# Fewer waits, merged semaphores and another order of the calls on every engine

**Trace summary.** How to read it: one execution, slowest core, us unless ns; L and a number is a source line. 1 busy time by engine, 2 the same in 40 slices (tenths; PEclk the granted TensorE clock), 3 DMA queues, 4 the chain that set the end, 5 groups by cost and what they waited for, 6 DMA issues and landing times.

```text
span 200.0 us, 3774 instructions; the slowest of 8 cores (196.9 to 200.0 us)
## 1 busy us (share of the span) xinstructions
PE 187.4 (94%) x1116; PEld 148.7 (74%) x1116; DVE 155.3 (78%) x445; ACT 128.3 (64%) x308; POOL 91.5 (46%) x124
## 2 busy tenths in 40 slices
PE   7799999999999999999999978999999999697990
PEld 3456968776778875877799945888887699696880
DVE  3279799969798788999857975457749999985983
ACT  2277977993589967996666146922567756954440
POOL 4054588577681665599499316700005535200000
PEclk9999999999999999999998799978999999999997
DMA  4489992000000000000000000000000000000000
GB/s 81 148 218 303 277 308 96 2 3 0 2 0 3 0 0 2 5 0 0 0 3 0 0 5 0 2 0 5 0 0 0 0 3 0 2 3 0 0 0 26
DMA packets 3706, 7.49 MB, mean 37 GB/s; under 512 B 1507, under 2 KB 1763, under 8 KB 3559
## 3 DMA queue, kind: packets, MB, share of 16 engines
q1 hardware_dynamic: 3687, 7.26, 12.8%
HBM read 7.12 MB, written 0.13 MB: 36 GB/s over the span
## 4 chain that ended last, share of the span: by engine, by line
PE 61%; DVE 14%; ACT 10%; issue 9%; DMA 3%; POOL 1%; SPq 1%; DVEq 0%; ACTq 0%; POOLq 0%
PE p_y L601 6%; PE turn L548 4%; PE p_diff L571 4%; PE p_out L623 4%; PE p_ds L605 3%; PE p_y L594 3%; DMA cst<-in_cst 3%; DVE run L1785 2%; PE turn L722 2%; PE p_gt L666 2%; PE turn L709 2%; DVE acc L1553 2%; PE turn L666 2%; PE p_diff L767 2%; ACT w L1263 2%
## 5 line engine op out<-in xcount | busy, mean ns | idle before, releaser
L336 POOL TENSOR_TENSOR mt<-gm,L 128x512 f32<-128x512 f32 x16 | 20.4, 1275 | 14.2 <-DVE gm L1563 11.4
L1553 DVE SCALAR_TENSOR_TENSOR acc<-turn,par,acc 128x511 f32<-128x511 f32 (+2 forms) x36 | 25.4, 741 | 0.8 <-ACT acc L1116 0.6
L395 POOL TENSOR_TENSOR w<-run,w 128x512 f32<-128x512 f32 x8 | 10.9, 1357 | 32.5 <-DVE run L1785 32.5
L310 POOL TENSOR_TENSOR st<-a,cst 128x512 f32<-128x512 f32 x16 | 17.5, 1102 | 16.1 <-DVE a L1537 13.4
L1161 ACT ACT_TABLE_LOAD x16 | 20.5, 1283 | 0.3
L571 PE MATMUL p_diff<-st,cst 128*128 128x512 f32 x32 | 16.6, 599 | 0.0
L601 PE MATMUL p_y<-xdt,mt 128*128 128x64 f32 x128 | 16.1, 269 | 0.0
L601 PEld LDWEIGHTS p_y<-xdt,mt 128*128 128x128 f32 x128 | 15.5, 192 | 0.1
L548 PE MATMUL turn<-u,win 128*128 128x512 f32 x24 | 12.1, 601 | 0.0
L345 POOL TENSOR_TENSOR xdec<-xdt,decay 128x256 f32<-128x256 f32 x16 | 11.0, 685 | 2.2 <-DVE btok L1568 1.7
L623 PEld LDWEIGHTS p_out<-wout,yT 128*128 128x128 f32 x64 | 9.2, 200 | 3.0 <-ACT yT L1183 1.9
(11 more groups left out here) (291 smaller groups left out, 539.2 us busy)
## 6 DMA issues: line engine op xcount, KB each, us to landing
watt<-in_watt SPq DMA_DIRECT2D x1, 1536.0 KB
win<-in_win SPq DMA_DIRECT2D x2, 322.0 KB, 5.3
x<-in_x SPq DMA_DIRECT2D x2, 256.0 KB, 4.5
wvn<-in_wvn SPq DMA_DIRECT2D x1, 512.0 KB
wo<-in_wo SPq DMA_DIRECT2D x1, 512.0 KB
gproj<-in_gproj SPq DMA_DIRECT2D x1, 512.0 KB
uproj<-in_uproj SPq DMA_DIRECT2D x1, 512.0 KB
dproj<-in_dproj SPq DMA_DIRECT2D x1, 512.0 KB
```

The lines of the kernel that those rows point to most:

```text
L310: v.tensor_tensor(st[g % 2][:, :, :], a[n % 2][:, c, :].unsqueeze(2).broadcast_to([P, NH, Q]), tri.unsqueeze(1).broadcast_to([P, NH, Q]), ...
L336: v.tensor_tensor(mt[g % 2][:, :, :], gm[g % 2][:, :].unsqueeze(1).broadcast_to([P, NH, Q]), L[g % 2][:, :, :], ALU.mult).then_inc(mt_read ...
L1553: v.scalar_tensor_tensor(acc[:, j, late:], turns[XBANK[i]][:, 0:TT - late], par[:, l, w:w + 1], acc[:, j, late:], ALU.mult, ALU.add).then_ ...
```

**Timings so far.**

| what | before |
|---|---|
| time, median of 3 runs | 219.72 us (219.63 to 219.83) |
| span of the profiled execution, slowest core | 200.0 us (the 8 cores: 196.9 to 200.0) |
| mean granted TensorE clock, dies 0 and 1 | 0.992, 0.992 |
| PE busy | 187.4 us (94%) |
| DVE busy | 155.3 us (78%) |
| ACT busy | 128.3 us (64%) |
| POOL busy | 91.5 us (46%) |
| instructions | 3774 |

**Computes.**

```python
x = L0_attn_x                                        # (2, 1024, 128)
x = layernorm(x + mamba_2_layers(x))                 # the bulk of the time
x = layernorm(x + ternary_ffn(x))
x = layernorm(x + rwkv_attention(x))                 # exp, cumulative sums, gate
x = layernorm(x + mixture_of_16_experts(x))

# one of the two Mamba layers
u = layernorm(h) * ln_w + ln_b
z, xBC, dt = split(u @ in_w.T)
dt = softplus(dt + dt_bias)
xBC = silu(causal_conv4(xBC) + conv_b);  xh, B, C = split(xBC)
state_t = exp(dt_t * A) * state_(t-1) + dt_t * x_t B_t;   y_t = state_t C_t + D * x_t
y = y * silu(z);  y = y * rsqrt(mean(y*y) + eps) * rms_w
h = h + y @ out_w.T
```

**Change tried.** Three things are done at once. Waits that another wait already covers are dropped, or are kept only at the first call that needs them; where two are left, their order is sometimes turned. Some semaphores are merged: `lss_ready` into `r2_ready`, `lden_ready` into `inv_ready`, `keep_set` into `rows_set`, `moe_step` into `att_step`. And the calls in the lists of TensorE, ScalarE, VectorE and GpSimd stand in another order; 27 calls of `stay_warm` are taken out and 27 put in. The core of the diff, by engine:

```diff
 # TensorE
 def chunk_front(g):
+    at(pe, gt_free, g)
+    if c == 0:
+        pe.wait_ge(silu_step, 3 * (n + 1))
     if g == 0:
         pe.wait_ge(rows_set, 6)
-    at(pe, silu_step, 3 * (n + 1))
-    at(pe, gt_free, g)
 def chunk_back(g):
     at(pe, yg_ready, g)
-    at(pe, xsd_ready, 2 * (n + 1))
+    if c == 0:
+        pe.wait_ge(xsd_ready, 2 * (n + 1))
...
+    at(pe, mt_ready, g + 1)
     at(pe, gt_free, g + 1)
-    at(pe, mt_ready, g + 1)
...
-    at(pe, state_ready, g)
     at(pe, xdec_ready, g + 1)
+    if first(g):
+        at(pe, state_ready, g)
 def turn_y(g):
+    at(pe, h_ready, g)
     at(pe, yg_ready, g + 1)
-    at(pe, h_ready, g)
 # TensorE's list, the start
 project_dt(0)
-project_x(0, 0)
+stay_warm(p_out)
 project_x(0, 2)
-stay_warm(p_out)
-project_x(0, 1)
-differences(0)
 stay_warm(p_out)
 stay_warm(p_out)
 stay_warm(p_out)
+project_x(0, 1)
+project_x(0, 0)
+differences(0)
 stay_warm(p_out)
+sums(0)
 differences(1)
 stay_warm(p_out)
-sums(0)
+turn_in(1)
+stay_warm(p_out)
+differences(2)
+stay_warm(p_out)
+project_z(0, 0)
+project_z(0, 1)
 stay_warm(p_out)
 stay_warm(p_out)
-differences(2)
-project_z(0, 0)
-project_z(0, 1)
-turn_in(1)
-stay_warm(p_out)
 chunk_front(0)
-stay_warm(p_out)
 project_dt(1)
 # VectorE
 def convolution(n, i, k):
...
-    at(dve, s_par, 32)
 def chunk_front(g):
-    if g == 0:
-        dve.wait_ge(s_cst, 16)
     at(dve, gt_full, g + 1)
-    at(dve, mt_ready, g - 1)
+    at(dve, ds_full, g - 1)
     v.tensor_tensor(gm[b][:, :], p_g, tri, ALU.mult).then_inc(gm_ready, 1)
-    at(dve, y_full, g - 1)
-    at(dve, xdec_ready, g - 1)
     v.tensor_tensor(xdt[b][:, :, :], p_xtok.rearrange("p (h e) -> p h e", h=NH), heads(dt[k][:, c, :]), ALU.mult)
-    at(dve, ds_full, g - 1)
     v.tensor_copy(btok[b][:, 0:DS], p_btok[:, 0:DS]).then_inc(gt_free, 1)
 # VectorE's list, the start
 stats(0)
 normed(0)
+stats(1)
 softplus_in(0)
+normed(1)
 softplus_out(0)
-stats(1)
-convolution(0, 0, 0)
 convolution(0, 2, 0)
...
 convolution(0, 1, 2)
-normed(1)
-magnitudes()
 chunk_front(0)
 # ScalarE
 def gated_rstd(g):
...
-    f(lss[:, g:g + 1], ss[:, g:g + 1], ACT.Ln, bias=eps[:, :], scale=1.0 / DI).then_inc(lss_ready, 1)
-    act.wait_ge(lss_ready, g + 1)
+    f(lss[:, g:g + 1], ss[:, g:g + 1], ACT.Ln, bias=eps[:, :], scale=1.0 / DI).then_inc(r2_ready, 1)
+    act.wait_ge(r2_ready, 2 * g + 1)
 # GpSimd
 def masked(g):
     at(pool, gm_ready, g + 1)
     at(pool, L_ready, g + 1)
-    at(pool, y_full, g - 1)
 def decayed(g):
     at(pool, gt_free, g + 1)
-    at(pool, decay_ready, n + 1)
-    at(pool, ds_full, g - 1)
+    if c == 0:
+        pool.wait_ge(decay_ready, n + 1)
```

More of the change, by code:

```diff
@@ L424, in _ @@
             steps(3)
+            gated_wout(0)
             carried_taps(0)
+            gated_wout(1)
+            decayed(0)
             masked(0)
-            decayed(0)
             masked(1)
             fade(1)
+            decayed(1)
             steps(4)
-            decayed(1)
-            gated_wout(0)
+            steps(5)
             masked(2)
             decayed(2)
-            steps(5)
-            gated_wout(1)
+            masked(3)
+            steps(6)
             fade(2)
             fade(3)
-            masked(3)
             decayed(3)
-            masked(4)
             decayed(4)
             fade(4)
+            masked(4)
             decayed(5)
-            steps(6)
+            masked(5)
+            fade(5)
             steps(7)
-            masked(5)
+            fade(6)
             masked(6)
-            add_input(0)
[L450 to L455, removed]
+            decayed(6)
+            steps(8)
+            decayed(7)
+            fade(7)
+            steps(9)
+            add_input(0)
             masked(7)
             steps(10)
-            fade(7)
+            steps(11)
+            carried_taps(1)
             masked(8)
             decayed(8)
-            carried_taps(1)
             masked(9)
+            decayed(9)
             fade(9)
-            decayed(9)
+            masked(10)
+            add_input(1)
             decayed(10)
-            steps(11)
             fade(10)
-            masked(10)
+            decayed(11)
             steps(12)
-            decayed(11)
             masked(11)
@@ L497, in _ @@
             hidden_sum(1)
+            ffn_input(1)
+            make_late()
             join_own(0)
@@ L620, in project_out @@
                 at(pe, yT_ready, g + 1)
-                at(pe, prep_ready, 2 * (g // NK + 1))
+                if first(g):
+                    pe.wait_ge(prep_ready, 2 * (g // NK + 1))
                 for i in range(2):
@@ L645, in ffn_up @@
             def ffn_up(t, b_):
[L647 to L652, removed]
                 if b_ >= 2:
                     pe.wait_ge(hid_ready, t * FB + b_ - 1)
+                else:
+                    pe.wait_ge(xlo_ready, t + 1)
+                if b_ == 0:
+                    if t:
+                        after_mamba(pe)
+                    else:
+                        pe.wait_ge(up_tern, 1)
+                        pe.wait_ge(z_read, 2 * M)
                 w = up_t[:, b_ * P:(b_ + 1) * P]
@@ L728, in own_block @@
                 k, n = f_ % 2, slice(f_ * P, (f_ + 1) * P)
[L729 to L734, removed]
+                if f_ == 0:
+                    pe.wait_ge(own_mix_ready, 3)
+                    pe.wait_ge(hlss_ready, 2 * NT)
+                    pe.wait_ge(hid_ready, NT * FB)
+                    pe.wait_ge(vt_ready, NPREV)
                 at(pe, prods_ready, f_ - 1)
@@ L801, in experts_out @@
                               stop=(j == NPR - 1), skip_group_check=True)
-                last.then_inc(moe_step, 1)
+                last.then_inc(att_step, 1)
             warm_up()
@@ L868, in _ @@
             project_x(2, 2)
-            turn_y(4)
+            chunk_back(6)
             project_x(2, 1)
-            chunk_back(6)
+            turn_y(5)
             project_x(2, 0)
-            project_out(4)
             differences(8)
             sums(2)
-            turn_y(5)
+            project_out(5)
+            differences(9)
+            mean_weight(1)
             chunk_back(7)
-            project_out(5)
+            turn_y(6)
             project_z(2, 0)
-            turn_y(6)
@@ L958, in _ @@
             ffn_up(1, 1)
-            values_turn(0)
+            ffn_up(1, 2)
+            ffn_down(1, 0)
+            ffn_up(1, 3)
             stay_warm(flat4(p_diff), G)
-            ffn_up(1, 2)
-            ffn_up(1, 3)
-            ffn_down(1, 0)
             ffn_down(1, 1)
+            stay_warm(flat4(p_diff), G)
             ffn_down(1, 2)
+            ffn_down(1, 3)
             ffn_sums(1, 0)
+            ffn_sums(1, 1)
             keys(1, 1)
-            ffn_sums(1, 1)
-            ffn_down(1, 3)
+            stay_warm(flat4(p_diff), G)
             gather(0, 0)
+            keys(2, 0)
             stay_warm(flat4(p_diff), G)
             gather(0, 1)
-            keys(2, 0)
+            keys(2, 1)
+            x2_turn(1)
             gather(1, 0)
-            x2_turn(1)
-            keys(2, 1)
             gather(1, 1)
@@ L979, in _ @@
             values_turn(1)
-            gather(2, 1)
             keys(3, 0)
             own_block(0)
+            own_decay(0)
             own_block(1)
-            own_decay(0)
-            gather(3, 0)
-            keys(3, 1)
+            gather(2, 1)
             own_decay(1)
             own_block(2)
-            keys(4, 0)
+            keys(3, 1)
             own_decay(2)
             own_block(3)
+            keys(4, 0)
+            own_decay(3)
             keys(4, 1)
-            own_decay(3)
             own_block(4)
+            own_block(5)
+            own_decay(4)
+            gather(3, 0)
+            gather(3, 1)
+            own_decay(5)
             keys(5, 0)
-            own_decay(4)
-            own_block(5)
+            own_block(6)
             keys(5, 1)
-            own_decay(5)
-            own_block(6)
-            gather(3, 1)
+            own_block(7)
             own_decay(6)
             gather(4, 0)
-            own_block(7)
             gather(4, 1)
             gather(5, 0)
+            gather(5, 1)
             own_decay(7)
-            gather(5, 1)
+            stay_warm(turns[1])
+            stay_warm(turns[1])
+            stay_warm(turns[1])
+            stay_warm(turns[1])
+            stay_warm(turns[1])
+            stay_warm(turns[1])
+            stay_warm(turns[1])
+            att_start()
             stay_warm(turns[1])
@@ L1288, in _ @@
             rstd(0)
+            affine(0)
+            rstd(1)
+            softplus(0)
             rates()
-            affine(0)
-            softplus(0)
-            leave(0, 0)
             leave(0, 2)
             leave(0, 1)
+            leave(0, 0)
             between(0)
-            rstd(1)
+            decays(0)
             between(1)
-            decays(0)
             tables("silu")
@@ L1303, in _ @@
```

(131 more changed lines are left out.)

318 lines of the change are left out of this document (154 added, 164 removed).

**Forecast.** The prediction took a string of small TensorE operations to bound most of the span, with VectorE setting the path in the first stage; gains from issue and a few waits summed to 2.1 us: 219.72 - 2.1 = 217.6 us, range 214.6 to 220.2.

**Outcome.** The kernel now needs 9.3% less time.

The kernel after took 199.03 us (median of 4 runs, 198.63 to 200.78) against 219.75 us (4 runs, 219.63 to 219.83) for the kernel before: ratio 0.9072, 95% interval 0.898 to 0.9164. That is 20.7 us, while the profiled span of the slowest core only went from 200.0 to 197.1 us. The number 219.75 can't be understood without one thing: in part of the executions of the kernel before, TensorE of two or more cores has a mean granted clock of only 0.85 to 0.86 of full speed, and those executions take 217.9 to 219.7 us against 199.4 to 203.3 us for the others. Beside each other in later runs on one chip, and without such executions, the kernel after took 198.79 us and the kernel before 200.61 us (medians of 4 and of 9 runs): ratio 0.9909, interval 0.9889 to 0.9928.

What follows compares the result with a forecast made beforehand.

Steps and rivals of the forecast that it cites:

- the last one: Final step for the whole kernel: 219.72 us less 2.1 us of gains gives 217.6 us.
- the 2.1 us of the sum: Total gain forecast on the path, from chunk fronts and backs, convolutions, second-tile moments and other thinned waits: 2.1 us.
- The base of the sum: Measured time of the kernel before, 219.72 us, from which the forecast gains were subtracted.
- the warming products as neutral: On TensorE, as many warming products are put in as taken out, so no gain was counted for them.
- delay in TensorE's list: In-order TensorE: a product ahead of a ready one stops both; ten 0.3 us stops give 220.6 us; slower: chance 0.20.
- The thinned waits, forecast 1.9 us: Dropped waits: 1.2 us at chunk fronts and backs, 0.6 us at convolutions, 0.1 us on ScalarE and VectorE.
- The 0.6 us for the convolutions: First stage, VectorE: every convolution loses a wait, saving 0.6 us of 1.4 us in three issue gaps.
- The stops ahead of a chunk's front: TensorE's weight loads there: 7 issue stops, 2.4 us; half, 1.2 us, counted, as much for backs, half of 2.4 hidden.
- The transposes of y: TensorE's weight loads ahead of them: 10 issue stops, 3.5 us; they lose no wait, so nothing was counted.
- The order, forecast 0.2 us: New order of calls: work moves between gaps already small; only the second tile's moments counted, 0.2 us.
- 0.2 us for the moments: Second tile's moments, 0.78 us, move ahead of the first step sizes into VectorE's wait for TensorE; 0.2 us counted.

**Why the prediction was wrong.**

The prediction said 217.6 us, 214.6 to 220.2; the measured time was 199.03 us. The direction was right, but the reason for nearly all of the gain was not in it. The failed step is the last one: 2.1 us were taken off 219.72 us, as if each execution of the kernel before took that long for its own work, and the effect of the new order on TensorE's clock was put at nothing. Without that effect the change is worth 1.8 us, close to the 2.1 us of the sum. That is luck in part: as told below, of its terms one measured nothing, and the others didn't come as forecast.

**The base of the sum.** The table before the change showed a time of 219.72 us beside a profiled span of 200.0 us. The text beside that table put the 19.7 us between them down to the start and end of the launch and said that the two are not compared, and the prediction left them unasked. They should have been compared. With the kernel after, and with the kernel before run again, each execution takes 1.8 us more than its longest span (200.15 against 198.4 us, 199.27 against 197.5 us). So 17.9 us of the 219.72 us were inside the spans of the timed executions and absent from the profiled one. The main cause of the measured outcome is that TensorE's granted clock no longer falls: in 15 of 65 later executions of the kernel before, two or four of the eight cores had a mean clock of 0.85 to 0.86 and the time was 217.9 to 219.7 us; the kernel after, in 8 executions, had no core under 0.99 and took 198.6 to 200.8 us. For the four executions of before that the first comparison used, no clocks are kept; that all four had the fall is inferred from their times, 219.63 to 219.83 us. By this, 18.9 of the 20.7 us are this fall, and 1.8 us all the rest. The 20.7 us are the gain only where the kernel before has the fall in most executions: 4 of 4 in the first comparison, 15 of 65 later.

**What keeps the clock up.** It is the new order, not the waits: the new lists with the old waits ran 200.1 to 201.6 us in 10 of 10 executions, the old lists with the thinned waits 218.9 to 219.6 us in 13 of 18. The thinned waits with the old lists had the fall more often than the kernel before. The effect of the order sits in the opening: with the thinned waits and only the first projections, copies and convolutions in the new order, 0 of 10 had it. The part of ScalarE and VectorE alone did it too (0 of 10), the part of TensorE alone nearly (1 of 11), and putting TensorE's part back in the kernel after did not bring the fall back (0 of 4). The prediction counted the warming products as neutral because 27 leave and 27 come; and it named delay in TensorE's list as the way in which the new order could matter, never the clock. The Trainium skill, page "TensorE: Matmul & The Clock Gate", Part 1, names a peak-current limiter that takes a whole die to 13/16 of the clock once three of its cores run dense matmuls, and holds it while the load lasts. The level agrees (0.81 here). The extent does not: cores 4 and 5 had it while cores 6 and 7 of the same die stayed at 0.996 to 1.00, and it was lifted by 174 us with TensorE still busy. The measurement decides: here it goes by pairs of cores.

**The thinned waits, forecast 1.9 us.** With the waits thinned and the order old, the executions without the fall gained 1.0 us (5 executions, ratio 0.995), half of what was forecast. With the order new, the same thinning took the time from 200.54 to 198.79 us (ratios of 0.9998 and 0.9909 beside the kernel before), 1.8 us. So what a dropped wait is worth depended on the order around it. The 0.6 us for the convolutions rested on a misreading: the three pieces of issue among them, 0.42, 0.50 and 0.50 us, were taken for gaps, but VectorE is busy through all three. The nine convolutions took 6.35 us before, 6.35 us on every core with the waits alone thinned (to 0.01 us), and 6.63 us with the new order: this term measured nothing. The stops ahead of a chunk's front, of which half of 2.4 us was to go, fell from 2.4 to 1.7 us with the thinned waits alone, but the waits of the same loads for other engines grew, and all stops there went from 4.0 to 4.3 us; only with the new order did they fall, to 2.3 us. The transposes of y, on which nothing was counted because no wait goes, gave more. The kernel before, core 3, one of five cores with the same 5.0 us, and then the kernel with the waits alone thinned (us in total, times, longest us):

```profile
PEld p_out L614 <- issue: 5.0, 11, 1.4
```

```profile
PEld p_out L622 <- issue: 1.8, 7, 0.3
```

With the waits for other engines, all stops ahead of these transposes went from 7.2 to 4.6 us on a typical core, with the lists of calls untouched. Their two waits changed places; other waits went in the same step, so that the turning did it is likely and not shown.

**The order, forecast 0.2 us.** The new order with the old waits gave 200.54 us, ratio 0.9998: nothing. With the thinned waits in place it gave 0.8 us more (0.9909 against 0.995). Two effects lie in it. With the old waits the median core got slower by it, 198.2 us against 197.3 us (medians over the executions without the fall), and the slowest stayed at 198.8 us; with both parts the median core has 196.4 us and the slowest 197.1 us. So the order brings the slowest core nearer to the others, whatever it does to a typical core. A likely cause of the spread can be seen. In the kernel before, single cores drop to half clock, 1.2 instead of 2.4 GHz, for some us in the middle, and the time is that of the slowest core. The profile of before, core 0 (with the drop) and then core 3 (without); the columns are the window and its length, the busy time of TensorE, its weight load, VectorE, ScalarE and GpSimd with the number of instructions, TensorE's granted clock, the DMA share and GB/s:

```profile
106.00:108.00 2.00, 1.72 (x18) 1.67 (x16) 1.97 (x6) 1.01 (x6) 2.00 (x3) 1.00 0.00 0
108.00:110.00 2.00, 2.00 (x15) 2.00 (x15) 0.74 (x2) 1.21 (x5) 2.00 (x3) 0.73 0.00 0
110.00:112.00 2.00, 2.00 (x10) 1.91 (x10) 1.91 (x6) 0.00 (x0) 1.73 (x3) 0.50 0.00 0
112.00:114.00 2.00, 2.00 (x16) 1.70 (x15) 1.86 (x10) 0.50 (x2) 0.00 (x0) 0.92 0.00 0
```

```profile
106.00:108.00 2.00, 1.70 (x16) 1.66 (x16) 0.88 (x4) 1.11 (x5) 2.00 (x3) 1.00 0.00 0
108.00:110.00 2.00, 2.00 (x19) 1.90 (x18) 1.78 (x4) 0.11 (x1) 2.00 (x4) 1.00 0.00 0
110.00:112.00 2.00, 1.37 (x9) 0.89 (x8) 1.97 (x13) 0.00 (x0) 0.55 (x1) 1.00 0.00 0
```

TensorE's timeline of core 0 around the drop, and the same work on core 3:

```profile
106.30 0.95 PE L675 MATMUL turn<-cst,hsq 128*128 128x1 f32 x8
107.53 0.41 PE L614 MATMUL p_out<-cst,yg 128*128 128x128 f32 x2 [0.28 <-DVE s L1607]
107.78 0.95 PE L675 MATMUL turn<-cst,hsq 128*128 128x1 f32 x8
108.59 1.77 PE L666 MATMUL turn<-down_t,hid 128*128 128x128 f32 x8
110.16 1.06 PE L623 MATMUL p_out<-wout,yT 128*128 128x128 f32 x4
```

```profile
105.12 0.95 PE L675 MATMUL turn<-cst,hsq 128*128 128x1 f32 x8
106.37 0.41 PE L614 MATMUL p_out<-cst,yg 128*128 128x128 f32 x2 [0.30 <-DVE s L1607]
106.62 0.95 PE L675 MATMUL turn<-cst,hsq 128*128 128x1 f32 x8
...
108.41 0.61 PE L623 MATMUL p_out<-wout,yT 128*128 128x128 f32 x4
```

Ahead of the drop TensorE runs two groups of sums one column wide with a wait between them; at half clock the four products of the output projection then take 1.06 us instead of 0.61 us. Core 3 runs the same with the same wait and doesn't drop, so this sequence doesn't always bring it. Four cores of this execution, among them core 0, show such a drop (one of them only at 130 us, behind the sums of the second tile) and have spans of 197.6 to 200.0 us; the other four 196.9 to 197.4 us. Core 0, with 200.0 us, drops a second time at 130 us. With the new lists the two groups of sums of the first tile stand side by side between dense products. In four profiled executions with the new order in this stretch, with the new waits or with the old, no core drops between 20 and 160 us; in all seven with the old order in it two to five cores do, between 106 and 115 us. In executions that weren't profiled it may still come: one of the kernel after had a core with 199.0 us at a clock of 0.991 and took 200.78 us. In the usual case the slowest core is within 1 us of the median core. That the drop makes the spread is so far a reading of these cores; why the thinned waits gain more in the new order was not tested.

**The opening, forecast 0.2 us for the moments.** The moments of the second tile were to be computed while VectorE waits for TensorE. They did move off their old place, and on the slowest core of after they then stood 2.57 us waiting for the load of their tokens, which the prediction hadn't in it: this early load became part of the chain. The first products of a chunk started at 20.80 us against 21.02 us before. That is a difference of the forecast size, but the start of the convolutions differs by up to 1.2 us among the cores of one execution, so it is not shown to be the gain.

**What to carry to other kernels.**

Put the measured time beside the span of the profiled execution before any sum: where the gap is 20 us and launch and end take 2, the profiled execution was not a typical one, and the spans and clocks of several executions must be seen first. On a kernel that fills all cores, compare how often a version shows the fallen clock as well as its undisturbed time, over many executions; a change of a few calls within the first 15 us was worth some 19 us in some executions and nothing in the others. Before a piece of issue in the chain is counted as a gap, look at whether the engine was busy in it: here it was, and the 0.6 us put on three such pieces came to nothing. Add all stops ahead of an instruction, and not those named issue alone, before and after. And price two parts of a change together as well as apart: the same thinned waits gained 1.0 us in the old order and 1.8 us in the new one.

**What the runs showed of the hardware.**

- TensorE's clock falls to 0.81 on pairs of cores (0 and 1, 2 and 3, 4 and 5, 6 and 7), one to three pairs at a time, shortly after 14 us in the profiled case, and it lasts until 173 us with TensorE busy throughout its last 3 us; the pair is not the same from one execution to the next. Such an execution takes 217.9 to 219.7 us, once 229.3 us, and the other cores keep the spans that they have without it (195.4 to 200.9 us in the kernels with the old opening).
- How often it comes depends on the kernel: 13 of 18 executions with the old opening and thinned waits, 15 of 65 with the old opening and the old waits, 1 of 53 with any part of the new opening. In the first comparison the kernel before took its 219.7 us in 4 of 4. No product was added or removed between these kernels. What starts it is open.
- Single cores drop to half clock (0.50 granted) for some 3 us near 110 us, two to five of the eight in each of seven profiled executions with the old order of calls in that stretch, and none in four with the new order. A core with the same products and the same 0.30 us wait just before can keep its clock.
- With the lists of calls untouched, the thinned waits left TensorE's stops ahead of a chunk's front, where one of two waits went, at 4.3 us against 4.0, while the stops ahead of the transposes of y, where two kept waits changed places, went from 7.2 to 4.6 us on a typical core. Other waits went in the same step, so the turning is not isolated.
